# Prologue work redistributed, eight column-sum rounds ahead of unit 0 and nine final groups in a one-core graph-attention kernel

**Profile.** The page is one execution under the profiler, slowest core; times in us unless marked ns, Lnnn a source line. Parts: engine busy times, 40 slices in busy tenths (PEclk is TensorE's granted clock), DMA queues, the critical chain, the costliest instruction groups (busy, mean ns, idle before and its releaser), DMA issues.

```text
span 875.9 us, 33518 instructions
## 1 busy us (share of the span) xinstructions
PE 858.8 (98%) x14742; PEld 853.6 (97%) x14742; DVE 678.6 (77%) x1215; ACT 557.1 (64%) x998; POOL 293.2 (33%) x576
## 2 busy tenths in 40 slices
PE   7999999999999999999999999999999999999997
PEld 7999999999999999999999999999999999999996
DVE  6898878787787878777787878778787887878356
ACT  4899868566684856568485656858565675867101
POOL 6222435132332413243332314233231423332323
PEclk9899999999999999999999999999999999999999
DMA  6999999999998897979888897988889698820143
GB/s 130 109 134 109 125 109 125 108 123 111 114 104 85 104 96 93 105 90 97 86 102 91 100 105 84 101 87 102 86 105 105 72 101 86 91 30 15 32 87 85
DMA packets 53746, 83.77 MB, mean 96 GB/s; under 512 B 10656, under 2 KB 18912, under 8 KB 53600
## 3 DMA queue, kind: packets, MB, share of 16 engines
q0 software_dynamic: 33792, 67.11, 77.6%
q1 hardware_dynamic: 18608, 13.47, 5.6%
q10 hardware_dynamic: 1200, 1.05, 0.4%
HBM read 278.73 MB, written 4.23 MB: 323 GB/s over the span
## 4 chain that ended last, share of the span: by engine, by line
PE 84%; DVE 1%; POOL 1%; ACT 1%; issue 0%; POOLq 0%; DVEq 0%
PE psA L922 46%; PE psL L962 24%; PE psT L902 11%; PE psA L962 2%; PE psA L1004 1%; ACT below L750 0%; PE psT L995 0%; DVE masks L566 0%; POOL p L329 0%; DVE masks L570 0%; DVE sums L582 0%; POOL h L329 0%; POOLq L67 0%; POOL adj_ring L425 0%; DVE below L556 0%
## 5 line engine op out<-in xcount | busy, mean ns | idle before, releaser
L922 PE MATMUL psA<-V,masks 128*128 128x130 f16 x8192 | 507.0, 220 | 2.8 <-DVE V L619 1.7
L750 ACT ACTIVATE below<-s_rows,t_column 128x512 int8<-128x512 f32 x774 | 480.6, 719 | 0.0
L922 PEld LDWEIGHTS psA<-V,masks 128*128 128x128 fp8e4 x8192 | 475.3, 98 | 3.9 <-DVE V L619 2.5
L962 PE MATMUL psL<-h,adj_ring 128*128 128x129 f16 x3712 | 246.9, 220 | 0.8 <-POOL h L329 0.8
L582 DVE TENSOR_TENSOR sums<-sums,psL 128x516 f32<-128x516 f32 x208 | 143.7, 691 | 130.0 <-issue 113.2
L962 PEld LDWEIGHTS psL<-h,adj_ring 128*128 128x128 fp8e4 x3712 | 219.8, 98 | 1.0 <-POOL h L329 0.9
L566 DVE TENSOR_TENSOR masks<-psT,below 128x1024 uint16<-128x1024 uint16 x256 | 175.2, 684 | 16.0 <-PE psT L902 10.6
L570 DVE TENSOR_TENSOR masks<-psT,masks 128x1024 uint16<-128x1024 uint16 x256 | 177.3, 693 | 8.9
L902 PE MATMUL psT<-ident,adj_ring 128*128 128x128 bf16 x2048 | 156.6, 219 | 0.0
L556 DVE TENSOR_SCALAR below<-s_rows,neg_t_column 128x512 int8<-128x512 f32 x250 | 130.9, 524 | 0.0
L902 PEld LDWEIGHTS psT<-ident,adj_ring 128*128 128x128 bf16 x2048 | 125.5, 98 | 0.2
(11 more groups left out here) (132 smaller groups left out, 406.2 us busy)
## 6 DMA issues: line engine op xcount, KB each, us to landing
adj_ring<-adj POOLq DMA_DIRECT2D x64, 1024.0 KB, 13.9
s_rows<-s_dram SPq DMA_DIRECT2D x15, 256.0 KB, 5.8
xb<-x SPq DMA_DIRECT2D x16, 128.0 KB, 2.0
x_dram<-xb SPq DMA_DIRECT2D x16, 128.0 KB, 5.4
out<-adj_ring SPq DMA_DIRECT2D x8, 256.0 KB, 2.6
adj_ring<-x SPq DMA_DIRECT2D x2, 512.0 KB, 6.0
adj_ring<-x ACTq DMA_DIRECT2D x2, 512.0 KB, 6.5
adj_ring<-L_gnn_W SPq DMA_DIRECT2D x2, 16.0 KB, 4.6
```

The lines of the kernel that those rows point to most:

```text
L750: last = act.activation(G[:, u % GB, q, :, l], srow[:, u // US % SR, :], ACT.Sign, bias=tcol[:, tile:tile + 1])
L922: last = pe.matmul(psA[:, b, VW * k:VW * k + VW], mask[:, q, b * P:b * P + P, l], V[:, tile, VP * k:VP * k + VW], start=(c == 0 and q == 0 ...
L962: last = pe.matmul(sum_bank(v, i)[:, HW * t:HW * t + HW], ring[:, start:start + P], h2[:, (s + k) % 3, b, 0:HW], start=(t == 0 and k == 0 ...
```

**Old kernel.**

- median of 3 runs: 877.22 us (876.87 to 878.47)
- the profiled execution: its own time, its span: 877.98 us, 875.9 us
- TensorE busy: 858.8 us, 98% of the span
- VectorE, ScalarE, GpSimd busy: 678.6, 557.1, 293.2 us
- TensorE busy in 0 to 20, 20 to 40 us: 14.99, 18.60 us, granted clock 0.91, 0.83
- TensorE busy in 160 to 840 us: 679.16 of 680 us, granted clock 1.00
- TensorE busy in 860 to 876 us: 9.43 of 16 us

**Computes.**

```python
h = maximum(layernorm(x), 0)
Wh = h @ W
e = leaky_relu((Wh @ a1)[:, None] + (Wh @ a2)[None, :], 0.2)
x = x + elu(softmax(where(adj > 0, e, -9e15), axis=1) @ Wh)
h = maximum(layernorm(x), 0)
x = x + relu((adj.T @ h) @ U.T / adj.sum(axis=0)[:, None])
```

**Patch.** In the prologue, copies of W, W @ a, U and the first Wh group move from VectorE to ScalarE; the fourth centring moves from GpSimd to VectorE; the five steps on `norm` are spread through VectorE's later ones; 12 transposes are added ahead of the row maxima; two small steps of V's denominator move to GpSimd. All eight rounds of column sums stand ahead of unit 0, with Wh as the moving operand (64 columns) and `rstd0` as the weights (one column), where Wh was the weights and `rstd0` the moving column. Pieces of V are begun earlier in VectorE's order. Loads 6 to 10 are issued at other places among GpSimd's steps, and the steps of strip 0 at other units. The last gatherings end in nine groups, seven of eight tiles and two of four, and the addition of the last is on VectorE. The same diff, cut:

```diff
-V_LOADS = {3: 4, 5: 5, 7: 6, 8: 7}
-V_SUMS = 4
-WH_ON_DVE = (0, 4, 8)
-EARLY = 9
+V_LOADS = {3: 4, 5: 5}
...
+V_SUMS = 8
+WH_ON_DVE = (4, 8)
+EARLY = 11
...
+WARM3 = 12
+DVE_STEPS0 = {2: 2, 5: 5, 7: 6, 8: 7}
+ACT_STEPS0 = {4: 3, 8: 6}
...
+FINAL = tuple((2 * f, 2) for f in range(7)) + ((14, 1), (15, 1))
...
                 bl = slice(16 * g, 16 * g + 16)
-                pool.wait_ge(sem("i_xc_pool"), g)
                 pool.tensor_tensor(sq[:, bl, :], xs[:, bl, :], xs[:, bl, :], ALU.mult).then_inc(sem("i_sq_pool"), 1)
 
             pool.memset(h2[:], HSCALE).then_inc(sem("i_h2"), 1)
             centred(1)
-            centred(2)
             pool.wait_ge(sem("x_landed2"), 16)
             pool.wait_ge(sem("x_landed3"), 16)
             load(0)
-            centred(3)
+            centred(2)
+            pool.wait_ge(sem("i_xc_pool"), 2)
             squared(2)
+            pool.wait_ge(sem("i_xc_dve"), 2)
             squared(3)
             load(1)
...
+            v_part(0)
+            pool.tensor_scalar(te, e12, VMAX * LOW, 1.0, ALU.mult, ALU.mult).then_inc(sem("v_te"), 1)
+            pool.wait_ge(sem("v_den_hi"), 1)
+            pool.tensor_scalar(den, Vk[:, :, :, D], -LOW, 1.0, ALU.mult, ALU.mult).then_inc(sem("v_den"), 1)
+            pool.wait_ge(sem("v_te"), 1)
+            pool.wait_ge(sem("v_den"), 1)
+            pool.tensor_tensor(Vk[:, :, :, DX + D], den, te, ALU.add).then_inc(sem("v_den_lo"), 1)
+            for c in range(1, NV):
                 v_part(c)
                 n = V_LOADS.get(c)
                 if n is not None:
...
                     load(n)
-
-            pool.wait_ge(sem("i_ps_Wh"), 16)
-            load(SPARE + 2)
-
-            flag, den, den_g, mean, rstd, recip, total, var = (small[:, i, :] for i in range(8))
+            pool.wait_ge(sem("i_ps_hT"), 8)
+            pool.wait_ge(sem("i_sq_pool"), 2)
+            pool.wait_ge(sem("i_sq_act"), 2)
+            load(SPARE)
+            load(SPARE + 1)
...
-                n, at_load = divmod(u + AHEAD, UC)
-                if at_load == 0 and EARLY <= n < NS * NC:
+                for n in LOADS0.get(u - US, ()):
...
+                    load(n)
...
-                if g == 0:
-                    need("i_mean", 1)
+                if g in (0, 3):
+                    need("i_mean", g + 1)
                     dve.tensor_tensor(xs[:, bl, :], xs[:, bl, :], columns(mean0, bl.start, bl.stop, D),
                                       ALU.subtract).then_inc(sem("i_xc_dve"), 1)
-
-                    need("i_ps_WT")
-                    dve.tensor_copy(WT2[:, 0:D], psA[0:D, 0, 0:D]).then_inc(sem("i_WT"), 1)
-                    dve.tensor_copy(WT2[:, D:P], psA[0:D, 0, 0:D]).then_inc(sem("i_WT"), 1)
                 if g == 1:
-                    need("i_ps_Wa")
-                    dve.tensor_copy(Wx[0:D, D:D + 2], psA[0:D, 1, 0:2]).then_inc(sem("i_Wa"), 1)
-                    dve.tensor_copy(Wx[D:P, 2 * D + 2:2 * D + 4], psA[D:P, 1, 0:2]).then_inc(sem("i_Wa"), 1)
-
-            Wh_out(0)
-            sum_sq(0)
-
...
-            need("i_g", 2)
-            dve.tensor_scalar(g_inv.bitcast(I32), norm.bitcast(I32), 1, None, ALU.logical_shift_right).then_inc(sem("i_g"), 1)
...
-            dve.tensor_scalar(te, e12, VMAX * LOW, None, ALU.mult).then_inc(sem("v_te"), 1)
             masks(0)
             v_low(0)
-            need("v_te")
-            need("v_den_hi")
-            dve.scalar_tensor_tensor(out=Vk[:, :, :, DX + D], in0=Vk[:, :, :, D], scalar=-LOW, in1=te, op0=ALU.mult,
-                                     op1=ALU.add).then_inc(sem("v_den_lo"), 1)
+            v_part(1)
             need("i_ps_sT")
...
-            v_part(1)
             below(1)
+            v_part(2)
             v_low(1)
...
                     below(u + 2)
-                if u // 2 + 2 < NV:
-                    (v_low if u % 2 else v_part)(u // 2 + 2)
+                if u % 2 and u // 2 + 2 < NV:
+                    v_low(u // 2 + 2)
+                if u % 2 and u // 2 + 3 < NV:
+                    v_part(u // 2 + 3)
...
 
                     need("i_ps_col", NB // 8)
-                    dve.tensor_scalar(mean_col, ones[0:D, :], psL[0:D, 0, 0:1], 1 / N, ALU.mult,
-                                      ALU.mult).then_inc(sem("i_mean_col"), 1)
+                    dve.tensor_scalar(mean_row, psL[0:1, 0, 0:D], 1 / N, None, ALU.mult).then_inc(sem("i_mean_row"), 1)
...
+            def gathered(f):
...
+                c, units = FINAL[f]
+                for v in range(NU - US + c, NU - US + c + units):
+                    add(v)
...
+                after(dve, sem("f_T"), f - 1)
...
+                dve.tensor_tensor(fin[:, f % 2, 0:2 * GT * units], acc[:, tiles, 0:D], acc[:, tiles, DX:HW],
+                                  ALU.add).then_inc(sem("f_added"), 1)
+                dve.reciprocal(rdeg[:, tiles], acc[:, tiles, D]).then_inc(sem("f_rdeg"), 1)
...
+            gathered(0)
+            for f in range(1, NF - 2):
+                gathered(f)
+                divided(f - 1)
+            gathered(NF - 2)
+            gathered(NF - 1)
+            for e in range(NF - 3, NF):
+                divided(e)
+
+            tiles = final_tiles(NF - 1)
+            need("x1_back", 16)
+            need("f_mean", NF)
+            dve.tensor_tensor(outs[:, tiles, :], outs[:, tiles, :], x1s[:, tiles, :], ALU.add).then_inc(sem("f_last"), 1)
...
+            need("i_ps_WT")
+            act.activation(WT2[:, 0:D], psA[0:D, 0, 0:D], ACT.Copy).then_inc(sem("i_WT"), 1)
+            act.activation(WT2[:, D:P], psA[0:D, 0, 0:D], ACT.Copy).then_inc(sem("i_WT"), 1)
...
+            need("i_ps_Wa")
+            act.activation(Wx[0:D, D:D + 2], psA[0:D, 1, 0:2], ACT.Copy).then_inc(sem("i_Wa"), 1)
+            act.activation(Wx[D:P, 2 * D + 2:2 * D + 4], psA[D:P, 1, 0:2], ACT.Copy).then_inc(sem("i_Wa"), 1)
...
+            need("i_ps_UT")
+            act.activation(UTx[0:D, 0:D], psL[0:D, 0, 0:D], ACT.Copy).then_inc(sem("i_UT"), 1)
+            act.activation(UTx[D:P, D:P], psL[D:P, 0, 0:D], ACT.Copy).then_inc(sem("i_UT"), 1)
...
+            for _ in range(WARM3):
+                pe.transpose(pT[1][:, 0:P], ident[:], ident[:])
...
-                    last = pe.matmul(psL[0:D, 0, 0:1], Wh[:, i, 0:D], rstd0[:, i:i + 1], start=(i == 0),
+                    last = pe.matmul(psL[0:1, 0, 0:D], rstd0[:, i:i + 1], Wh[:, i, 0:D], start=(i == 0),
...
+            sums(NU - 2)
+            final_transposed(NF - 3)
+            sums(NU - 1)
+            final_product(NF - 3)
+            final_transposed(NF - 2)
+            final_transposed(NF - 1)
+            final_product(NF - 2)
+            final_product(NF - 1)
```

More of the change, by code:

```diff
@@ L26 @@
 V_UNITS = 14
-V_LOADS = {3: 4, 5: 5, 7: 6, 8: 7}
-V_SUMS = 4
-WH_ON_DVE = (0, 4, 8)
-EARLY = 9
+V_LOADS = {3: 4, 5: 5}
+LOADS0 = {0: (8,), 5: (9,), 7: (10,)}
+V_SUMS = 8
+WH_ON_DVE = (4, 8)
+EARLY = 11
 AHEAD = 19
@@ L33 @@
 WARM2 = 16
-STEPS0 = {3: 2, 5: 3, 7: 5, 8: 6, 9: 7}
+WARM3 = 12
+DVE_STEPS0 = {2: 2, 5: 5, 7: 6, 8: 7}
+ACT_STEPS0 = {4: 3, 8: 6}
 WORDS = UNIT // 2
@@ L46 @@
 GW = GT * HW
+FINAL = tuple((2 * f, 2) for f in range(7)) + ((14, 1), (15, 1))
+NF = len(FINAL)
 EPS = 1e-5
@@ L125, in build @@
         a12, Wsq, sT = over(at + 1600, D, 2), over(at + 1664, D, D), over(at + 1920, D, P)
-        ones, mean_col = over(at + 2432, P, P), over(at + 2944, D, P)
+        ones, mean_row = over(at + 2432, P, P), over(at + 2944, 1, D)
         tm, stT = over(at + 3456, P, 1), over(at + 3460, 1, 1)
@@ L129, in build @@
         te = over(at + 3472 + 8192, P, 2, NB)
+        den = over((SPARE + 4) * N + 4 * NB * (D + 2) + 256 * 4, P, 2, NB)
         e12 = over((SPARE + 4) * N + 4 * NB * (D + 2), P, 2, NB)
@@ L184, in s_landed, with final_tiles @@
             return sem(f"s_landed{s % SR}"), 16 * (s // SR + (1 if s % SR else 0))
+        def final_tiles(f):
+            c, units = FINAL[f]
+            return slice(2 * GT * c, 2 * GT * (c + units))
         def pair(v):
@@ L244, in _ @@
             sp.dma_start(x1s, x1_dram.rearrange("(b p) d -> p b d", p=P)).then_inc(sem("x1_back"), 16)
[L246 to L250, removed]
+            ov = out.rearrange("(b p) d -> p b d", p=P)
+            for f in range(NF):
+                if f < NF - 1:
+                    sp.wait_ge(sem("f_out"), f + 1)
+                else:
+                    sp.wait_ge(sem("f_last"), 1)
+                sp.dma_start(ov[:, final_tiles(f), :], outs[:, final_tiles(f), :]).then_inc(sem("out_stored"), 16)
+            sp.wait_ge(sem("out_stored"), 16 * NF)
         @block.gpsimd
@@ L304, in _ @@
             pool.wait_ge(sem("i_ev"), 1)
-            for c in range(NV):
+            v_part(0)
[6 more added lines that the diff above has]
+            for c in range(1, NV):
                 v_part(c)
@@ L308, in _ @@
                 if n is not None:
[L309 to L312, removed]
                     load(n)
-            pool.wait_ge(sem("i_ps_Wh"), 16)
```

(131 more changed lines are left out.)

**Estimate beforehand.** The prediction took TensorE to set the time, almost without gaps in the steady loop, so only opening and end could move. Opening 2.8, round unit 28 0.7 and end 2.4 sum to 5.9 us: 877.2 to 871.3 us, range 868.2 to 874.8.

**Effect.** The edit saved 0.51% of the run time.

The changed kernel took 872.68 us (median of 5 runs, 872.43 to 873.47) against 877.0 us: ratio 0.9949, 95% interval 0.9936 to 0.9961. The medians are 4.3 us apart; the forecast was 871.3, inside a range of 868.2 to 874.8. It is some 0.7 us too much: the profiled execution of the kernel before was one of its longer ones (its spans beside the experiments go from 874.9 to 876.3 us, with medians of 875.1 and 875.2), that of the changed kernel a usual one.

A forecast was written before the change was run, and what follows sets the result against it.

The forecast's parts named there:

- The prologue: Opening up to the row maxima: ScalarE takes the Wh_out(0) copy, VectorE sheds about ten small steps; 2.3 us gained.
- The column sums: Ahead of unit 0: with 64 moving columns and the warm-up, all eight rounds at the higher clock take about 8 us.
- the forecast's strongest rival: Clock stays low through eight rounds (some 13 us), V chunks pace units, a later load stalls: 878.5 us; no own chance.
- Unit 0: Start of unit 0: column sums begin 2.3 us sooner but last longer, so it starts some 0.5 us later.
- From unit 0 to unit 15: Unit 0's products give back 1.07 us; of 4.4 us of rounds gone from the units some 2.2 come through.
- The bound named: Among the units: VectorE and ScalarE, also building V, hold two units to about 5.2 us against TensorE's 4.5.
- the opening: Start of the kernel through the early units: -0.5 + 1.1 + 2.2 = 2.8 us gained.
- Round unit 28: TensorE's 0.75 us wait for h2 from GpSimd: with loads behind the steps, 0.7 us gained.
- The end: Last gathering to last add, 5.3 us: half the tiles, add moved from GpSimd to VectorE (about 0.4 us); 2.4 us gained.

**Why the prediction was right, and where its terms were off.**

The changed kernel took 872.7 us against 877.0 (ratio 0.9949, 0.9936 to 0.9961); 871.3 was forecast. The direction, the range and the places of the gain were right; that the number came so near is in part luck, as the errors of its terms cancel. The main cause is the prologue: put into the kernel before by itself it brought its last row terms (t) 3.62 us sooner, kept 3.42 us up to the second layer's first product, and took the time to 874.9 us against 877.1 beside it, half of the measured 4.3 us. The shorter end is the next part: without it the kernel took 874.1 us, 1.4 more. If the parts add up, under 1 us is left for the new column sums, the order of V and the placing of loads together. Point by point, by the two traces:

**The prologue, forecast 2.3 us up to the row maxima: 3.6 us.** The forecast named TensorE's wait of 2.03 us for the first Wh copy, queued on VectorE. That was the right queue but not the whole of it. With that copy moved alone the wait turned up at the next copy as 2.55 us and the kernel took 877.6 us, no change. Only with other VectorE steps moved to ScalarE or put later as well did the chain get shorter; which of them did it was not tried singly. Without long stops the clock also stayed up: the kernel before had a granted clock of 0.51 from 14.2 to 17.7 us, behind its stop, and the changed one 1.00.

**The column sums, forecast at the full clock and 8 us for eight rounds: 7.31 us at a granted clock of 1.00.** This step held, and it was the one that the forecast's strongest rival hung on (a low clock, 13 us for the rounds, 878.5 us in all). With all eight rounds ahead but one moving column instead of 64, the clock averaged 0.57, the rounds took 12.27 us and the kernel 876.05 us: nearly the time of before, but 2.5 us under the rival's. TensorE shows as busy for all 12.90 us of that stretch, so a busy engine alone did not hold the clock up. The Trainium skill, "TensorE: Matmul & The Clock Gate", Part 1, says that the gate is set by how busy the array has been recently; by the profile's busy share this trace does not agree (12.90 of 12.90 us busy, clock 0.57), and the measurement decides.

**Unit 0, forecast 0.5 us later: 2.28 us sooner.** This was the step that failed in sign. Its own terms, 2.3 us sooner and 8 us of rounds instead of 5.57, give only 0.1 us later. The sums began 3.65 us sooner instead of 2.3, eight rounds took 1.74 us more than four had instead of 2.4, and the transposes between the sums and unit 0 ran at the full clock (0.37 us).

**From unit 0 to unit 15, forecast 1.1 + 2.2 us gained: 1.92 us.** Unit 0's product gave its 1.07 us back. Of the 4.4 us of rounds taken out from among the units only 0.85 came through, not 2.2. The bound named was the right one (pieces of V; in the changed kernel, too, two units take 5.1 to 5.2 us), and the waits for V grew from 1.7 to 4.7 us. So the opening gave 4.20 us, not 2.8: two errors, of +2.8 us ahead of unit 0 and -1.4 us behind it. Against four rounds ahead in the new form, eight are no gain at all: with four, unit 15 starts 0.64 us sooner and the time is the same, 873.1 us. Four rounds ahead in the old form, with all else changed, were not tried, so what the form is worth at the old places stays open.

**Round unit 28, forecast 0.7 us: 1.26 us.** The 0.75 us wait for h2 is gone, and 0.5 us of small waits with it. The prologue alone left that wait as it was, while the changed kernel with the old form of the sums, which comes to unit 15 later than the kernel before does (80.17 against 78.41 us), has no such wait and needs the same 31.19 us from there to the first product as the changed kernel. So neither the prologue nor an early opening took it away, but most likely the placing of loads and steps, which was not tried by itself.

**Not forecast: 1.4 us given back at unit 37.** GpSimd issues the loads of the adjacency, and the loads come no faster (the DMA engines are busy throughout, share 1.06 from 110 to 140 us): GpSimd stood 8.55 us ahead of one issue and 4.22 us ahead of the next. With TensorE 5.5 us ahead, GpSimd still sat at load 13 of the 64 until 128.4 us when a step on the second strip of rows was due, one that ScalarE waits for; ScalarE idled 8.47 us behind it, the sign tiles came late, and TensorE waited 1.25 us. With that load issued three units later the wait is gone and the kernel takes 871.4 us. With an even earlier opening (four rounds ahead) the wait was 1.76 us; with the old form of the sums, 6.0 us later at the second layer's first product, there was none, and the way to the tenth product took 28.51 us, as in the kernel before, not 29.93. Whoever comes sooner waits longer, so part of a gain ahead of this point is lost here.

**The end, forecast 2.4 us: 1.0 to 1.1 us.** With the eight groups and GpSimd's last addition put back the kernel took 874.1 us, 1.4 more. Behind the last group's first step 1.9 us were gained (3.4 us against 5.3), but 0.6 us was lost ahead of it, as VectorE does the first step of the group before it between the last two gatherings (0.93 us at 862.50), and 0.3 us behind it, from the last addition to the end of the span. The last addition took 0.73 us on VectorE, not 0.4.

Sum by the traces: 4.20 + 1.26 - 1.42 - 0.12 + 1.08 = 5.0 us. The forecast of 5.9 us came near because the opening and the stretch round unit 28 were under-forecast by 1.4 and 0.6 us, while the giving back and the end together were over-forecast by 2.9. The medians show only 4.3 us. The profiled execution of the kernel before had a mean clock of 0.993, and those with spans of 874.9 us 0.995 to 0.997; so its opening, where the clock fell, is probably some 0.7 us longer than usual, and the gain of the opening nearer to 3.5 us.

**What to carry to other kernels.**

When a wait on a busy in-order engine is to be removed, count the work queued ahead of the next hand-over too: moving one copy only moved the wait (2.03 us became 2.55 at the next copy). When one engine issues loads and also does steps that others wait for, a faster opening runs into the same load rate; place each issue behind the step that is due, as moving one load did here for 1.3 us. And where a product can be written either way round, look at the granted clock under each form, and behind it: moving 64 columns instead of one turned 12.3 us into 7.3 here.

**What the runs showed of the hardware.**

A TensorE that was busy in every microsecond of the stretch by the profile was granted 0.57 of its clock on average with one moving column per matmul (weights 128 x 64), and 1.00 with 64 (weights 128 x 1), behind the same prologue and transposes. With the new prologue alone in the kernel before, the four old rounds ahead of unit 0 ran at a granted clock of 1.00 (3.89 us), and unit 0's product behind them at 0.53 (3.49 us where 1.98 is usual): there the price of the old rounds showed behind them.

A step of VectorE stretched beside one of GpSimd: the same addition of 128 x 256 out of SBUF took 0.93 us at 862.50, while GpSimd was adding, and 0.43 us at 864.21, when it was not. A gathering of 128 x 516, which reads PSUM, did not stretch (0.68 us at 861.72 beside GpSimd's addition, 0.66 us at 863.44 without). The last addition of 128 x 256, 0.73 us on VectorE with GpSimd still at work, was no faster than half of GpSimd's 1.27 us for 128 x 512. This was seen, not tested.
